# Prologue of a fused attention and mixture kernel: first operand stacks issued by three engines, projections cut in two between the row scores, turned maxima amid the next row scores

## What was changed

- The keys of the first quad are still issued by SyncE, but part by part as each split is done; its first queries go out from GpSimd (high parts) and ScalarE (the others), its late queries from SyncE after the keys.
- TensorE begins the first row scores after three of the four value projections. The fourth, and the two projections of the second quad, are cut into two pieces each and stand after row scores 3, 5, 8, 10, 13 and 15. The 16 row scores on the first half of the keys come first, the 16 on the second half behind them.
- The copies of the first value projections go from VectorE to ScalarE. The two remainders of the second quad stand after maxima 18 and 22 (before: 4 and 8).
- TensorE turns the first maxima after the ninth row score of the next half, not ahead of the first.

```diff
-FIRST_MAX_USE, FIRST_USES = 8, 9
+FIRST_MAX_USE, FIRST_USES = 4, 5
+BY_KEY_HALVES = [2 * i for i in range(MAX_UNITS // 2)] + [2 * i + 1 for i in range(MAX_UNITS // 2)]
+PROJECT_AFTER, FIRST_REMAINDERS, TURNED_AFTER = (3, 5, 8, 10, 13, 15), (18, 22), 8
...
+            def first_stacks():
+                for half in range(2):
+                    cols = slice(half * HALF, (half + 1) * HALF)
+                    for part, ready in ((0, hi_done), (1, mid_done), (2, split_done)):
+                        sp.wait_ge(ready, half + 1)
+                        for r in range(PARTS):
+                            if K_PART[r] == part:
+                                sp.dma_start(KS[HD * r:HD * r + HD, 0, :, cols], HML[P // 2:P, part, cols]).then_inc(stack_ready[0] if half else first_keys, 16)
+                for r in range(PARTS):
+                    sp.dma_start(QS[HD * r:HD * r + HD, 0, 1, :, :].rearrange("d m t -> d (m t)"),
+                                 HML[0:P // 2, Q_PART[r], HALF:2 * HALF]).then_inc(late_queries[0], 16)
...
             load_x(0)
-            load_stacks(0, 1)
+            first_stacks()
             load_stacks(1, 2)
             load_maxima(0)
...
+            pool.wait_ge(hi_done, 1)
+            for r in range(PARTS):
+                if Q_PART[r] == 0:
+                    pool.dma_start(QS[HD * r:HD * r + HD, 0, 0, :, :].rearrange("d m t -> d (m t)"),
+                                   HML[0:P // 2, 0, 0:HALF]).then_inc(first_queries, 16)
...
-            pool.wait_ge(misc_free, 6)
+            pool.wait_ge(tr0_out, PAIRS + 4)
             values(0, 0)
-            split(1, 0, 6)
-            split(1, 1, 7)
+            split(1, 0, 2)
+            split(1, 1, 3)
...
             high_part(0, None, 1, 6)
+            act.wait_ge(split_done, 1)
+            for r in range(PARTS):
+                if Q_PART[r] > 0:
+                    act.dma_start(QS[HD * r:HD * r + HD, 0, 0, :, :].rearrange("d m t -> d (m t)"),
+                                  HML[0:P // 2, Q_PART[r], 0:HALF]).then_inc(first_keys, 16)
+            for g in range(4):
+                act.wait_ge(v_ready, g + 1)
+                act.activation(VS[:, 2 * g:2 * g + 2, :], ps[:, g % 3, :].rearrange("p (t c) -> p t c", t=2), ACT.Copy).then_inc(tr0_out, 1)
             for half in range(2):
                 act.wait_ge(qk_ready, 3 + half)
-                act.wait_ge(first_keys, 16 * PARTS)
+                act.wait_ge(first_keys, 16 * (PARTS + 3))
+                act.wait_ge(first_queries, 16 * 3)
                 high_part(0, DMAS, half, 7 - half)
...
-            for g in range(4):
-                project_v(0, g, 3 if g == 3 else 0, g % 3)
-            for half in range(2):
-                project_qk(0, 1, half, 1 + half, 7 - half)
-            pe.wait_ge(stack_ready[0], 16 * STACK_DMAS)
-            pe.wait_ge(first_keys, 16 * PARTS)
-            for n in range(MAX_UNITS):
-                row_scores(0, n)
+            for g in range(3):
+                project_v(0, g, 0, g)
+            pe.wait_ge(first_keys, 16 * (PARTS + 3))
+            pe.wait_ge(first_queries, 16 * 3)
+            for at, n in enumerate(BY_KEY_HALVES):
+                if at == MAX_UNITS // 2:
+                    pe.wait_ge(stack_ready[0], 16 * STACK_DMAS)
+                row_scores(0, n, at)
+                if at in PROJECT_AFTER:
+                    job, part = divmod(PROJECT_AFTER.index(at), 2)
+                    if job == 0:
+                        if part == 0:
+                            pe.wait_ge(tr0_out, PAIRS + 1)
+                        project_v(0, 3, 0, 0, range(part, part + 1))
+                    else:
+                        project_qk(0, 1, job - 1, job, 8 - job, range(part, part + 1))
             pe.wait_ge(late_queries[0], 16 * PARTS)
             pe.wait_ge(ident_bf_ready, 1)
-            transpose_maxima(0, FIRST_MAX_USE)
             for n in range(EARLY_UNITS):
                 row_scores(1, n)
+                if n == TURNED_AFTER:
+                    transpose_maxima(0, FIRST_MAX_USE)
...
-            for g in range(4):
-                values_out(0, g, g % 3)
-            for n in range(MAX_UNITS):
-                row_max(0, n)
-                if n in (4, 8):
-                    remainder(1, n // 4 - 1, 8 - n // 4)
+            for at, n in enumerate(BY_KEY_HALVES):
+                row_max(0, n, at)
+                if at in FIRST_REMAINDERS:
+                    half = FIRST_REMAINDERS.index(at)
+                    remainder(1, half, 7 - half)
```

More of the change, by code:

```diff
@@ L385, in build @@
         late_queries = [sem(f"late_queries{j}") for j in range(NQ)]
-        first_keys = sem("first_keys")
+        first_keys, first_queries = sem("first_keys"), sem("first_queries")
         v_ready, vq_ready = sem("v_ready"), sem("vq_ready")
@@ L453, in load_stacks @@
                         rows = slice(HD * r, HD * r + HD)
[L454 to L457, removed]
+                        if half:
                             sp.dma_start(KS[rows, slot, :, :].rearrange("d m t -> d (m t)"), HML[P // 2:P, K_PART[r], :]).then_inc(stack_ready[j], 16)
@@ L605, in _ @@
                 first_norm_scale(0, k)
+            pool.wait_ge(hi_done, 1)
[3 more added lines that the diff above has]
+                                   HML[0:P // 2, 0, 0:HALF]).then_inc(first_queries, 16)
+            pool.sem_inc(stack_ready[0], 16 * PARTS)
             pool.sem_inc(tr_out, 2)
@@ L1110, in first_transposes, with project_qk, project_v @@
                     mm.then_inc(tr0_ready, 1)
-            def project_qk(b, j, half, use, bank=7):
-                shared_bank(use)
-                for kt in range(KT):
+            def project_qk(b, j, half, use, bank=7, tiles=range(KT)):
+                if 0 in tiles:
+                    shared_bank(use)
+                for kt in tiles:
                     mm = pe.matmul(ps[:, bank, :], wqk[:, kt, j, :], XNT[:, kt, ds(b * XCOLS + (PAD + half * HALF), HALF)],
                                    start=(kt == 0), stop=(kt == KT - 1))
[L1117 to L1121, removed]
+                if KT - 1 in tiles:
+                    mm.then_inc(qk_ready, 1)
+            def project_v(b, g, use, bank=7, rows=range(2)):
+                if 0 in rows:
+                    shared_bank(use)
+                for s in rows:
                     t = 2 * g + s
@@ L1125, in project_v, with row_scores @@
                                        start=(kt == 0), stop=(kt == KT - 1))
-                mm.then_inc(v_ready, 1)
-            def row_scores(g, n):
+                if 1 in rows:
+                    mm.then_inc(v_ready, 1)
+            def row_scores(g, n, at=None):
                 q, half = divmod(g, 2)
                 m, qt, kh = n // TB, n // 2 % (TB // 2), n % 2
-                unit = g * MAX_UNITS + n
+                unit = g * MAX_UNITS + (n if at is None else at)
                 if unit >= ROW_BANKS:
@@ L1641, in values_out, with row_max @@
                 dve.wait_ge(v_ready, b * 4 + g + 1)
-                if not (isinstance(b, int) and b == 0):
-                    dve.wait_ge(vq_ready, b * NQ)
+                dve.wait_ge(vq_ready, b * NQ)
                 dve.tensor_copy(VS[:, 2 * g:2 * g + 2, :], ps[:, bank, :].rearrange("p (t c) -> p t c", t=2)).then_inc(misc_free, 1)
-            def row_max(g, n):
-                unit = g * MAX_UNITS + n
+            def row_max(g, n, at=None):
+                unit = g * MAX_UNITS + (n if at is None else at)
                 dve.wait_ge(max_scored, unit + 1)
```

## The computation

```python
def attn(query, Wqkv, Wproj, bproj):            # 4 batches, 1024 rows, 16 heads of 16
    mixed = x @ Wqkv.T                          # q, k, v
    attn = jnp.einsum('gqd,gkd->gqk', q, k) * norm
    attn = jax.nn.softmax(attn, axis=-1)
    ctx = jnp.einsum('gqk,gkd->gqd', attn, v)
    return ctx @ Wproj.T + bproj
x = x + attn(layernorm(x)); x = x + ffn(layernorm(x))
x = x + ssm(layernorm(x));  x = x + ffn(layernorm(x))
```

## Baseline

| | |
|---|---|
| median of 3 runs | 1779.1 us (1776.92 to 1779.38) |
| the profiled execution | 1773.55 us, span 1771.8 us |
| TensorE busy | 1676.4 us (95%) |
| VectorE busy | 1245.3 us (70%) |
| ScalarE busy | 936.2 us (53%) |
| GpSimd busy | 548.4 us (31%) |
| chain that ended last | PE 75%, POOL 8%, issue 6%, DVE 6% |
| first of the 40 slices (44 us each): PE, DVE, ACT | 6, 5, 1 tenths busy |
| mean granted TensorE clock | 0.985 |

### One profiled run, no edit

The page is one execution under the profiler, slowest core; times in us unless marked ns, Lnnn a source line. Parts: engine busy times, 40 slices in busy tenths (PEclk is TensorE's granted clock), DMA queues, the critical chain, the costliest instruction groups (busy, mean ns, idle before and its releaser), DMA issues.

```text
span 1771.8 us, 27312 instructions
## 1 busy us (share of the span) xinstructions
PE 1676.4 (95%) x8974; PEld 856.9 (48%) x8975; DVE 1245.3 (70%) x2382; ACT 936.2 (53%) x1871; POOL 548.4 (31%) x744
## 2 busy tenths in 40 slices
PE   6999999999999999999998999987989999989998
PEld 3233343333333333232275699544646464647995
DVE  5888878888898887888366433677685867764334
ACT  1377767777677766777832333245363637323331
POOL 3223012230123211110413466212515160644660
PEclk8799999999999999999999999999999999999999
DMA  3222212012222112220313322400000000043226
GB/s 97 53 36 38 37 37 57 19 23 37 61 37 37 25 17 34 37 37 2 96 66 119 104 94 90 139 19 1 1 7 1 6 1 24 1 180 97 93 86 205
DMA packets 68367, 95.14 MB, mean 54 GB/s; under 512 B 11514, under 2 KB 53371, under 8 KB 67996
## 3 DMA queue, kind: packets, MB, share of 16 engines
q1 hardware_dynamic: 58994, 71.85, 16.4%
q0 software_dynamic: 7488, 20.46, 3.7%
q10 hardware_dynamic: 1770, 1.33, 0.3%
HBM read 44.13 MB, written 22.81 MB: 38 GB/s over the span
## 4 chain that ended last, share of the span: by engine, by line
PE 75%; POOL 8%; issue 6%; DVE 6%; ACT 2%; DMA 1%; SPq 1%; DVEq 0%; POOLq 0%; ACTq 0%
PE ps L1162 14%; PE ps L1135 14%; PE ps L1150 13%; PE ps L1391 4%; PE ps L1483 3%; PE ps L1115 3%; PE ps L1343 3%; PE ps L1473 3%; PE ps L1297 2%; PE ps L1302 2%; POOL experts_y L721 2%; PE ps L1401 2%; POOL G L766 2%; POOL XR L716 2%; PE ps L1260 1%
## 5 line engine op out<-in xcount | busy, mean ns | idle before, releaser
L1651 DVE TENSOR_REDUCE MX<-ps 128x1 f32<-128x512 f32 x1024 | 644.5, 683 | 62.4 <-PE ps L1135 54.9
L875 ACT ACTIVATE PB<-ps 128x512 f32<-128x512 f32 x1024 | 543.8, 600 | 221.9 <-PE ps L1150 221.0
L1135 PE MATMUL ps<-KS,QS 96*128 96x512 bf16 x1024 | 400.3, 392 | 5.5 <-DVE MX L1651 3.2
L1150 PE MATMUL ps<-QS,KS 99*128 99x512 bf16 x1024 | 346.8, 381 | 2.3 <-ACT PB L875 2.3
L1162 PE MATMUL ps<-PB,VQ 128*32 128x512 f32 x2048 | 273.5, 605 | 0.1
L1135 PEld LDWEIGHTS ps<-KS,QS 96*128 96x128 bf16 x1024 | 99.3, 97 | 308.7 <-DVE MX L1651 240.2
L1150 PEld LDWEIGHTS ps<-QS,KS 99*128 99x128 bf16 x1024 | 99.6, 98 | 125.4 <-ACT PB L875 56.2
L1391 PE MATMUL ps<-XRT,WT 128*128 128x128 f32 x1248 | 152.3, 275 | 3.2 <-DVE WT L1891 3.2
L1391 PEld LDWEIGHTS ps<-XRT,WT 128*128 128x128 f32 x1248 | 145.6, 192 | 3.7 <-issue 2.1
L716 POOL DMA_INDIRECT XR<-experts_x,IDX x78 | 79.6, 1020 | 77.9 <-PE ps L1382 61.3
L1897 DVE TENSOR_TENSOR HT<-ps,SGR 128x256 f32<-128x256 f32 x78 | 33.1, 424 | 94.9 <-ACT SGR L955 94.9
(11 more groups left out here) (250 smaller groups left out, 2470.8 us busy)
## 6 DMA issues: line engine op xcount, KB each, us to landing
QS<-HML SPq DMA_DIRECT2D x192, 64.0 KB, 2.7
KS<-HML SPq DMA_DIRECT2D x90, 128.0 KB, 4.5
ARENA<-in_w_gu SPq DMA_DIRECT2D x16, 512.0 KB, 7.5
experts_x<-XS SPq DMA_DIRECT2D x16, 512.0 KB, 2.9
XS<-experts_y SPq DMA_DIRECT2D x16, 512.0 KB, 5.6
XIN<-in_x SPq DMA_DIRECT2D x16, 256.0 KB, 4.0
X<-in_x SPq DMA_DIRECT2D x4, 1024.0 KB, 10.7
WD<-in_w_down SPq DMA_DIRECT2D x2, 2048.0 KB, 9.6
```

The lines of the kernel that those rows point to most:

```text
L875: act.activation(PB[:, ks % 2, m, :], ps[:, (step * QH + m) % SCORE_BANKS, :], ACT.Exp, scale=float(HD) ** -0.5).then_inc(exp_done, 1)
L1135: pe.matmul(ps[:, ROW_BANK + unit % ROW_BANKS, :], QS[0:ROWS, q % STACKS, half, m, qt * P:(qt + 1) * P], KS[0:ROWS, q % STACKS, m, kh * HA ...
L1150: pe.matmul(ps[:, n % SCORE_BANKS, :], KS[0:SROWS, slot, m, kt * P:(kt + 1) * P], QS[0:SROWS, slot, half, m, :], start=True, stop=True).th ...
L1651: dve.tensor_reduce(MX[:, g % 2, n:n + 1], ps[:, ROW_BANK + unit % ROW_BANKS, :], AX.X, ALU.max).then_inc(max_taken, 1)
```

## A guess before measuring

VectorE's maxima were to pace the prologue, and TensorE, busy nine tenths of the time behind it, to carry the lead. Scores starting 9 us earlier, of which 8.5 counted, gave 1770.5 us, range 1767 to 1775.

## Timing with the edit

New time over old: 0.9955, so close to no change.

The kernel after the change took 1769.39 us (median of 7 runs, 1767.79 to 1773.53) against 1778.21 us before (7 runs, 1775.69 to 1779.38). The ratio is 0.9955 with a 95% interval of 0.9944 to 0.9967, which is 8.0 us less (5.9 to 10.0).

A forecast was written before the change was run, and what follows sets the result against it.

The forecast's parts named there:

- The first maximum starts at 25.7 us.: In the prologue, VectorE's first maximum starts at 25.7 us instead of 33.0, after three value projections ending at 25.2 us.
- VectorE sets the pace; the reduced maxima at 46.5 us.: In VectorE's run: 32 maxima at 0.60 and two remainders at 0.7 are 20.6 us, ending 46.5 not 54.9, 8.4 us earlier.
- The row scores need half of the keys and the first queries, issued by three engines at once.: At the prologue's start, row scores stop waiting for the second half of the keys, last of eighteen DMAs at 0.63 us.
- The gap of 2.37 us goes too.: After the reduced maxima, VectorE's 2.37 us wait for the turning disappears, and the twelve early maxima end at 53.8 us.
- The stacks drain near 54 us as before, so the scores start at about 54.7 us, 9 us earlier.: At prologue's end, the turned maxima load behind the second quad's stacks; scores start at 54.7 not 63.9 us, 8.5 counted.
- The way to slower: In the prologue, clock 0.50, pieces at 1.8 us cost 8 us, queries land 5 us late: 1783 us, chance 0.03.

## Looking back

### Why the prediction was right, and where steps of it missed

The measured 1769.39 us lies in the range (1767 to 1775) and 1.1 us below the point of 1770.5 us. The main cause of the gain is that VectorE's run of 32 maxima, which sets the pace of the prologue, begins earlier, since the first row scores no longer wait for the second half of the keys and for three projections. Its first maximum started at 25.69 us and not at 33.04 us, 7.35 us earlier, where the ratio gives a gain of 8.0 us; counted from the start of the value projections 5.7 to 6.5 us of that stand in each of the four profiled executions with these instructions. Behind the prologue TensorE is busy nine tenths of the time, so the lead stays: the first weighted value of the attention starts 8.4 us earlier, the last one 8.5 us. The undone parts bear this out. The first weighted value starts 5.5 us earlier than before with SyncE alone issuing the first keys and queries, 2.9 us with the projections whole ahead of the row scores, and 2.9 us with all keys awaited; the repeated runs gained 5.7, 4.3 and 2.7 us.

- **"The first maximum starts at 25.7 us."** It started at 25.69 us, and that it fits so closely is luck. I had put it down to three value projections that end at 25.2 us and to transfers that land at about the same time, for which I had no sum. The projections began and ended 0.9 us earlier than that (24.30 us, 18.96 + 5.34); TensorE then waited 0.96 us for the last queries, which landed at 25.22 us. In three other executions with the same instructions the first maximum started at 25.47, 26.99 and 27.53 us.
- **"VectorE sets the pace; the reduced maxima at 46.5 us."** Their reduction ended at 46.71 us (46.52 + 0.19), 8.2 us earlier than before. The pieces of projection hid as said: nineteen maxima in 11.45 us with no gap, at a clock of 1.00 until 36 us. With the projections whole ahead of the row scores the first score came 4.10 us later and the kernel lost 3.7 us of the gain (0.9976 against 0.9955, of 1778 us). My sum held no idle time in the run and so took for granted, without saying so, that the 0.79 us which VectorE had waited before its first remainder would go; it went.
- **"The row scores need half of the keys and the first queries, issued by three engines at once."** Two things were counted as one here. With the row scores waiting for all keys the first score came 5.6 us later and the kernel kept only 2.7 us of its gain (0.9985). With SyncE alone issuing, it came 1.44 us later and the kernel kept 5.7 us (0.9968). The losses of the three undone parts against the whole change (5.3, 3.7 and 2.3 us, each the difference of the ratios times 1778 us, and each uncertain by about 3 us either way, an estimate from the intervals of the ratios) add up to more than the gain. That they do so because whichever comes last sets the start of the same maxima is argued and not shown.
- The Trainium skill states in its page "DMA: Bandwidth & Descriptors", section "Issuing engines are not separate DMA queues", that transfers of all issuing engines run on the same 16 DMA engines and that several issuers save only the time of issue. The trace agrees: three issuers raised the DMA share from 0.28 to 1.17 between 23 and 26 us but the bytes only from 95 to 136 GB/s, and the first maximum came 1.35 us earlier than with SyncE alone, less than the spread of executions with three issuers (25.47 to 27.53 us).
- **"The gap of 2.37 us goes too."** This is the idle time in which VectorE had waited for the turning of the maxima. It went, and was worth nothing: with the maxima turned first again the gap was back, the first score came 9.66 us after the reduced maxima (9.63 us with the later turning), and the ratio was 0.9944. In the sum I had let the load and not the gap end the prologue, which was right.
- **"The stacks drain near 54 us as before, so the scores start at about 54.7 us, 9 us earlier."** This is the step that failed in its size: they started at 56.15 us, 7.73 us earlier. I gave the load no more than 0.7 us behind the stacks and did not add up its own way: the maxima were turned at 50.89 us, the load issued at 51.79 us and landed at 55.68 us, 3.89 us later. So the distance from the reduced maxima to the first score grew from 9.14 us before (54.74 to 63.88) to 9.63 us. The miss is 1.45 us of the prologue. The total came out near all the same, and in part by luck: of the 9 us I had counted only 8.5, and behind the first score 0.70 us came back that I had not forecast, as four pieces of projection took 1.92 us and not 2.62 us: the granted clock was 1.00 from 60 us after the change and still 0.50 until 68 us before.
- What holds the load is the traffic and not the order in SyncE's queue alone: issued on ScalarE's queue it took 4.19 us, and with earlier turning as well 5.28 us, while in the kernel before, on idle DMA engines, its bytes had moved within 1.8 us of the issue. The Trainium skill says, same page, section "Queues, rings and completion order", that each DMA engine takes its queues in turn, a packet at a time. The run with the load on ScalarE's queue and the turning after the fifth row score agrees as far as it goes: between 54 and 55 us the load's 51 packets moved beside the 145 of the full queue. But it had been issued at 50.97 us, and none of its packets moved in the first 3 us. If a queue of its own had spared it that wait, the scores would have started when VectorE's early maxima allow it, at about 55 us (an estimate: 48.46 and ten maxima of 0.60, then one row score of 0.4); they started at 56.71 us. Where the load waits is open.
- **The way to slower**, a clock at 0.50 while pieces and row scores alternate, did not come in the profile of the change, but it is real. With the row scores waiting for all keys the clock was 0.50 from 30 to 33 us, and the run of maxima took 22.8 and not 20.8 us. With the maxima turned first again, an execution whose instructions are those of the change up to there, the clock was 0.50 from 28 to 31 us and the run took 22.5 us. That cost 1.6 to 2.0 us, not the 8 us that I had named for six slow pieces, and the clock rose before all six were done.

### What to carry to other kernels

In a prologue, find the engine that will set the pace of its longest run and ask what its first instruction truly needs: half of the keys served 16 of 32 row scores, and waiting for the rest cost 5.3 us in the repeated runs. Work that another engine has to do anyway belongs in that run, in pieces shorter than the buffers between the two engines cover (1.0 us pieces under three banks of 0.60 us). Before closing a gap, look for a second chain that ends at the same time: here the load of the turned maxima did, and closing a gap of 2.37 us on VectorE gave nothing.

### What the runs showed of the hardware that was not expected

- Three issuers on small copies from SBUF to SBUF (64 KB each) filled the DMA engines at 136 GB/s, where one issuer moved 95 GB/s at a share of 0.28: the share rose fourfold, the bytes by 1.4, and the copies of keys took 4.2 us (median) and not 2.6 us before the change. One issuer can fill them as well: in the kernel before, SyncE's 128 and 64 KB copies alone had a share of 0.95 at 143 GB/s from 45 to 50 us.
- A load of 12 KB took 3.89 to 5.28 us from issue to landing while copies of 64 KB and more were under way, on either of two queues; on idle engines its bytes had moved within 1.8 us.
- The granted clock fell to 0.50 around the start of the row scores in two executions, although TensorE was busy most of the time while it stayed there: with the row scores waiting for all keys, TensorE having been idle 3.54 us (0.50 from 28 to 34 us), and with the maxima turned first again, idle 1.57 us (0.50 from 28 to 31 us). After 1.74 us of idle time, in an execution with the maxima turned after the fifth row score and their load on ScalarE's queue, it stayed at 1.00 until 41 us. So the length of the idle time alone does not tell them apart.
